# Attention scores made twice, the second time transposed, in a fused attention and mixture-of-experts block

## The edit

Queries and keys are split into three bf16 parts by GpSimd, written to DRAM and read back stacked, so that six products of parts lie on 96 partitions and one bf16 matmul makes one head's scores. These scores serve only for the row maxima. For the first sequence of a pair a matmul adds the causal mask and VectorE reduces a whole bank; for the second, VectorE adds the mask itself. The maxima are split in two, transposed, and copied by DMA into two more rows of the stacked queries. The scores are then made again with keys and queries exchanged, which gives them transposed and with the maximum subtracted; one exponential covers four heads, GpSimd clears the masked half, and fp32 matmuls 32 columns wide multiply by the values and by ones. The output comes out transposed. The pipeline has six stages, PSUM banks are shared in turn, the step orders of all engines are new, ScalarE fetches its tables four times a step instead of twice, and it no longer copies the values out (VectorE does). The step orders are left out of the diff.

```diff
+        q_part = sb("q_part", [P, 3, KC, 2 * P], BF16)
+        k_part = sb("k_part", [P, 3, KC, 2 * P], BF16)
+        QS = sb("QS", [P, H, 2, P], BF16)
+        KS = sb("KS", [P, H, 2, P], BF16)
+        ident_b = sb("ident_b", [P, P], BF16)
+        causal_b = sb("causal_b", [P, P], BF16)
+        vz = sb("vz", [P, 2, KC, 4, 4 * HD])
+        one_z = sb("one_z", [P, 4 * HD])
+        neg_max = sb("neg_max", [P, 2, KC, 4, 2])
+        max_part = sb("max_part", [P, 2, 2, H], BF16)
+        max_row = sb("max_row", [2 * H, 2, P], BF16)
...
+        S_BANK = [0, 2, 1, 0, 0, 2, 1, 2]
+        T_BANK = [1, 0, 2, 0, 0, 2, 1, 0]
+        E_BANK = [5, 5, 6, 5, 5, 6, 5, 6]
+        O_BANK = [7, 7]
+        ROW_BANK = [4, 3]
+        PREP_BANK = [0, 1, 2, 5, 6, 7]
+        MASK_PE = (0, 1, 2, 3)
...
+            def keep_parts(part, dram, split, kept, stacked, p):
+                wait_alone(sp, stacked, 48 * p)
+                for t, value in enumerate((1, 3, 4)):
+                    wait_alone(sp, split, 4 * p + value)
+                    for a in range(KC):
+                        sp.dma_start(dram[t, :, a, :, :].rearrange("d h t -> h d t"), part[:, t, a, :]).then_inc(kept, 16)
...
+            def stack_queries(p):
+                wait_alone(sp, q_kept, 96 * p + 96)
+                wait_alone(sp, st_done, 8 * p)
+                src = rows_of(q_kept_dram)
+                dst = QS[:].rearrange("p h s t -> p (h s t)")
+                width = H * 2 * P
+                sp.dma_start(dst[0:3 * HD], src[0].unsqueeze(0).broadcast_to([3, HD, width])).then_inc(q_stacked, 16)
+                sp.dma_start(dst[3 * HD:5 * HD], src[1].unsqueeze(0).broadcast_to([2, HD, width])).then_inc(q_stacked, 16)
+                sp.dma_start(dst[5 * HD:6 * HD], src[2]).then_inc(q_stacked, 16)
...
+            def stack_maxima(p, s):
+                wait_alone(sp, row_ready, 2 * p + s + 1)
+                wait_alone(sp, st_done, 8 * p - 4 * (1 - s))
+                for t in range(2):
+                    sp.dma_start(QS[PARTS + t:PARTS + t + 1, :, s, :], max_row[t * H:(t + 1) * H, s, :]
+                                 ).then_inc(row_stacked, 16)
...
-            def scores(p, m):
...
-            def transposed_exp(p, u):
...
-            def times_v(p, u):
...
+            def scores(p, u):
+                s, a, m = u // 4, u // 2 % 2, u % 2
+                bank = banks[S_BANK[u]]
                 if u == 0:
...
+                    pe.wait_ge(q_stacked, 48 * p + 48)
+                    pe.wait_ge(k_stacked, 48 * p + 48)
+                if u in MASK_PE:
+                    mm(bank[:, :], ident_b[:], causal_b[:].unsqueeze(1).broadcast_to([P, 4, P]), start=True, stop=False)
+                for g in range(4):
+                    h = 8 * a + 2 * g + m
+                    last = mm(bank[:, g * P:(g + 1) * P], QS[0:PARTS, h, s, :], KS[0:PARTS, h, s, :],
+                              start=u not in MASK_PE, stop=u not in MASK_PE or g == 3)
+                last.then_inc(s_done, 1)
+            def transpose_maxima(p, s):
+                pe.wait_ge(part_step, 4 * p + 2 * s + 2)
+                mm(banks[ROW_BANK[s]][0:2 * H, 0:P], max_part[:, s, :, :], ident_b[:], start=True, stop=True
+                   ).then_inc(row_done, 1)
+            def scores_T(p, u):
+                s, a, m = u // 4, u // 2 % 2, u % 2
+                bank = banks[T_BANK[u]]
+                pe.wait_ge(row_stacked, 64 * p + 32 * s + 32)
+                for g in range(4):
+                    h = 8 * a + 2 * g + m
+                    last = mm(bank[:, g * P:(g + 1) * P], KS[0:PARTS + 2, h, s, :], QS[0:PARTS + 2, h, s, :],
+                              start=True, stop=True)
+                last.then_inc(st_done, 1)
+            def times_v(p, r):
+                s, a = divmod(r, 2)
+                bank = banks[O_BANK[s]]
+                if r == 0:
+                    pe.wait_ge(v_ready, 2 * p + 2)
+                pe.wait_ge(masked, 8 * p + 2 * r + 2)
+                o, z = a * P, (2 + a) * P
+                for m in range(2):
+                    for c0, w in ((o, vz[:, s, a]), (z, None)):
+                        for g in range(4):
+                            l = one_z[:, m * 32:(m + 1) * 32] if w is None else w[:, g, m * 32:(m + 1) * 32]
+                            last = mm(bank[32 * g:32 * g + 32, c0:c0 + P], l, eT[:, 2 * r + m, g, :],
+                                      start=m == 0 and w is not None, stop=m == 1, skip_group_check=True)
                 last.then_inc(pv_done, 1)
...
             def exps(p, u):
...
-            def exp_hi(p, u):
...
+                act.wait_ge(st_done, 8 * p + u + 1)
+                wait(act, pv_done, 4 * p + u // 2 - 3)
+                nc.scalar.activation(eT[:, u, :, :], banks[T_BANK[u]][:, :].rearrange("p (g t) -> p g t", g=4),
+                                     ACT.Exp).then_inc(exp_ready, 1)
+            def rows_out(p, s):
+                act.wait_ge(row_done, 2 * p + s + 1)
+                wait(act, row_stacked, 64 * p - 32 * (1 - s))
+                nc.scalar.activation(max_row[:, s, :], banks[ROW_BANK[s]][0:2 * H, 0:P], ACT.Copy).then_inc(row_ready, 1)
...
             def row_max(p, u):
...
+                s, a, m = u // 4, u // 2 % 2, u % 2
+                bank = banks[S_BANK[u]]
+                wait_alone(dve, s_done, 8 * p + u + 1)
+                if u in MASK_PE:
+                    last = v.tensor_reduce(neg_max[:, s, a, :, m], bank[:, :].rearrange("p (g t) -> p g t", g=4), AX_X,
+                                           ALU.max, negate=True)
+                else:
+                    wait_alone(dve, max_ready, 8 * p + u - 1)
+                    for g in range(4):
+                        last = v.tensor_tensor_reduce(unused[:, u % 2, g, :], bank[:, g * P:(g + 1) * P], causal,
+                                                      -1.0, 3.4e38, ALU.add, ALU.min,
+                                                      accum_out=neg_max[:, s, a, g, m:m + 1])
                 last.then_inc(max_ready, 1)
-            def exp_lo(p, u):
...
-            def normalise(p, u):
...
+            def split_maxima(p, s):
+                nm = neg_max[:, s].rearrange("p a g m -> p (a g m)")
+                dve.wait_ge(max_ready, 8 * p + 4 * s + 4)
+                wait(dve, row_done, 2 * p - (1 - s))
+                v.tensor_copy(max_part[:, s, 0, :], nm).then_inc(part_step, 1)
+                dve.wait_ge(part_step, 4 * p + 2 * s + 1)
+                v.tensor_tensor(max_part[:, s, 1, :], nm, max_part[:, s, 0, :], ALU.subtract).then_inc(part_step, 1)
+            def values_out(p):
+                dve.wait_ge(v_done, p + 1)
+                wait(dve, pv_done, 4 * p)
+                bias = bv_row[:].rearrange("p (x r d) -> p x r d", r=2, d=HD)
+                for s in range(2):
+                    v.tensor_tensor(vz[:, s].rearrange("p a g (r d) -> p (a g) r d", d=HD)[:, :, 0:4:3, :],
+                                    banks[VALUES][:, s * C:(s + 1) * C].rearrange("p (x r d) -> p x r d", r=2, d=HD),
+                                    bias, ALU.add).then_inc(v_ready, 1)
+            def normalise(p, s):
+                bank = banks[O_BANK[s]][:, :].rearrange("p (n a t) -> p n a t", n=2, a=KC)
+                dve.wait_ge(pv_done, 4 * p + 2 * s + 2)
+                v.reciprocal(inv_sum[:], bank[:, 1]).then_inc(inv_ready, 1)
+                dve.wait_ge(inv_ready, 2 * p + s + 1)
+                wait(dve, oTl_ready, p)
+                v.tensor_tensor(oT[:, :, s, :], bank[:, 0], inv_sum[:], ALU.mult).then_inc(o_ready, 1)
...
+            def split_first(p, x, part, rest, ready, kept, done):
+                wait_alone(pool, kept, 96 * p)
+                wait_alone(pool, ready, p + 1)
+                round_to(part[:, 0], x[:]).then_inc(done, 1)
+                pool.wait_ge(done, 4 * p + 1)
+                g.tensor_tensor(rest[:], x[:], part[:, 0], ALU.subtract).then_inc(done, 1)
+            def split_rest(p, part, rest, done):
+                wait_alone(pool, done, 4 * p + 2)
+                round_to(part[:, 1], rest[:]).then_inc(done, 1)
+                pool.wait_ge(done, 4 * p + 3)
+                g.tensor_tensor(part[:, 2], rest[:], part[:, 1], ALU.subtract).then_inc(done, 1)
...
+            def mask(p, u):
+                wait_alone(pool, exp_ready, 8 * p + u + 1)
+                g.affine_select(eT[:, u, :, :], eT[:, u, :, :], pattern=[[0, 4], [1, P]], compare_op=ALU.is_ge,
+                                fill=0.0, base=0, channel_multiplier=-1).then_inc(masked, 1)
```

More of the change, by code:

```diff
@@ L164, in flamingo_block @@
         y = sb("y", [P, 2, C])
-        table = sb("table", [P, 2])
+        table = sb("table", [P, 12])
         banks = [ctx.enter_context(nc.psum_tensor(f"bank{i}", [P, 512], F32)) for i in range(8)]
[L168 to L173, removed]
+        STAGES = 6
+        X_T = 3
+        QUERIES = 4
+        C_T = 4
+        KEYS = 4
+        VALUES = 3
+        O_PROJ = 4
```

(166 more changed lines are left out.)

647 lines of the change are left out of this document (297 added, 350 removed).

## The program it belongs to

```python
def attention(query, key, value, wq, bq, wk, bk, wv, bv, wo, bo):
    q = split(einsum('btc,oc->bto', query, wq) + bq) * HEAD_DIM ** -0.5
    k = split(einsum('btc,oc->bto', key, wk) + bk)
    v = split(einsum('btc,oc->bto', value, wv) + bv)
    scores = where(key_index <= query_index, q @ k.T, neg_inf)
    o = softmax(scores, axis=-1) @ v
    return einsum('btc,oc->bto', merge(o), wo) + bo

def ffn(tokens, gate_w, expert_w, expert_b, combine_w):
    probs = softmax(einsum('bsh,eh->bse', tokens, gate_w))
    top2_w, top2_idx = top_k(probs, 2)
    expert_out = silu(einsum('nh,edh->ned', flat, expert_w) + expert_b)
    mixed = sum(take(expert_out, top2_idx) * top2_w)
    return einsum('bsh,dh->bsd', mixed, combine_w)

x = x + tanh(g_xattn) * attention(layernorm(x), ctx, ctx, ...)
x = x + tanh(g_ffn) * ffn(layernorm(x), ...)
```

## Baseline

| | |
|---|---|
| median of 3 runs | 1267.42 us (1262.98 to 1267.68) |
| the profiled execution | 1264.63 us, span 1262.6 us |
| PE busy | 1128.1 us, 89% |
| DVE busy | 1042.4 us, 83% |
| ACT busy | 909.2 us, 72% |
| POOL busy | 588.6 us, 47% |
| mean granted TensorE clock | 0.904 |

### Its profile

One profiled execution on the slowest core, in us unless ns is written; L12 is line 12 of the kernel. 1 busy time (PEld: TensorE's weight loads), 2 busy tenths in 40 slices (PEclk: granted clock), 3 DMA queues, 4 the chain that ended last, 5 costly groups with the idle time before them and its releaser, 6 DMA issues.

```text
span 1262.6 us, 31410 instructions
## 1 busy us (share of the span) xinstructions
PE 1128.1 (89%) x9014; PEld 981.8 (78%) x9014; DVE 1042.4 (83%) x4009; ACT 909.2 (72%) x2192; POOL 588.6 (47%) x965
## 2 busy tenths in 40 slices
PE   4788899898989999898998989999898999989886
PEld 4677777787877888777787877778787788877774
DVE  4779888878888888988878888887888888898873
ACT  3777767877677777767778676787767777776763
POOL 3554435545444554434555443554544554443410
PEclk8889989989898998989989898998989999898997
DMA  5101101110101110101110010110010111010000
GB/s 155 29 24 35 35 17 33 33 33 17 33 17 33 33 33 17 33 17 33 33 33 25 25 33 17 33 33 29 20 33 17 33 33 33 17 33 10 18 9 17
DMA packets 41836, 37.76 MB, mean 30 GB/s; under 512 B 5320, under 2 KB 41808, under 8 KB 41808
## 3 DMA queue, kind: packets, MB, share of 16 engines
q1 hardware_dynamic: 41808, 37.42, 9.7%
HBM read 29.02 MB, written 8.39 MB: 30 GB/s over the span
## 4 chain that ended last, share of the span: by engine, by line
PE 77%; DVE 10%; issue 9%; ACT 1%; SPq 1%; DVEq 1%; DMA 0%; POOL 0%; ACTq 0%; POOLq 0%
PE bank L428 22%; PE bank L371 13%; PE bank L385 11%; PE bank L362 9%; PE bank L394 9%; PE bank L353 5%; DVE mix L911 2%; PE bank L413 2%; PE bank L492 2%; DVE neg_s L866 2%; PE bank L414 2%; DVE oT_lo L802 2%; DVE o_sum L890 1%; DVE w_nat L827 1%; ACT e_q L626 1%
## 5 line engine op out<-in xcount | busy, mean ns | idle before, releaser
L626 ACT ACTIVATE e_q<-neg_s,neg_max 128x128 f32<-128x128 f32 x1024 | 323.0, 397 | 41.2 <-DVE neg_max L866 41.2
L911 DVE SCALAR_TENSOR_TENSOR mix<-act_e,w_tok,mix 128x256 f32<-128x256 f32 x448 | 265.9, 650 | 4.5 <-ACT act_e L643 4.5
L866 DVE CUSTOM_DVE_ANT_0 neg_s<-bank,cst 128x128 f32<-128x128 f32 x1024 | 230.0, 284 | 13.5 <-PE bank L385 12.1
L873 DVE TENSOR_TENSOR e_lo<-bank,e_hi 128x512 f16<-128x512 f32 x256 | 175.8, 687 | 59.4 <-ACT e_hi L633 58.0
L428 PE MATMUL bank<-ew_hi,x2T_hi 128*128 128x512 f32 x512 | 215.9, 422 | 1.3 <-ACT act_e L643 1.3
L428 PE MATMUL bank<-ew_hi,x2T_lo 128*128 128x512 f32 x512 | 203.2, 397 | 0.0
L428 PE MATMUL bank<-ew_lo,x2T_hi 128*128 128x512 f32 x512 | 202.4, 395 | 0.0
L643 ACT ACTIVATE act_e<-bank 128x512 f32<-128x512 f32 x256 | 152.5, 597 | 60.2 <-PE bank L428 60.2
L1067 POOL TENSOR_SCALAR k_round<-k 128x512 fp32r<-128x512 f32 x32 | 19.9, 621 | 374.8 <-ACT k L689 374.8
L633 ACT ACTIVATE e_hi<-bank 128x512 f16<-128x512 f32 x256 | 152.4, 595 | 37.0 <-PE bank L394 34.2
L394 PE MATMUL bank<-cst,e_q 128*128 128x128 f32 x1024 | 167.6, 290 | 4.3 <-DVE e_lo L873 4.0
(11 more groups left out here) (133 smaller groups left out, 2843.8 us busy)
## 6 DMA issues: line engine op xcount, KB each, us to landing
x_in<-in_x_dram SPq DMA_DIRECT2D x32, 256.0 KB, 2.7
c_in<-in_ctx_dram SPq DMA_DIRECT2D x32, 256.0 KB, 2.8
x_res<-in_x_dram SPq DMA_DIRECT2D x32, 256.0 KB, 2.9
out_dram<-y SPq DMA_DIRECT2D x32, 256.0 KB, 2.2
w_nat<-in_L_ffn_expert_w_dram SPq DMA_DIRECT2D x8, 256.0 KB, 4.5
w_nat<-in_L_xattn_wq_dram SPq DMA_DIRECT2D x1, 256.0 KB, 5.2
w_nat<-in_L_xattn_wk_dram SPq DMA_DIRECT2D x1, 256.0 KB, 5.4
w_nat<-in_L_xattn_wv_dram SPq DMA_DIRECT2D x1, 256.0 KB, 5.6
```

The lines of the kernel that those rows point to most:

```text
L626: last = nc.scalar.activation(e_q[:, u % 4, j, :], neg_s[:, u % 4, j, :], ACT.Exp, bias=neg_max[:, u, j:j + 1], scale=-1.0)
L866: last = v.tensor_tensor_reduce(neg_s[:, u % 4, j, :], S[u % 2][:, j * P:(j + 1) * P], causal, -1.0, 3.4e38, ALU.add, ALU.min, accum_out=n ...
L873: v.tensor_tensor(e_lo[:, u % 2, :, :], TB[:, :].rearrange("p (j t) -> p j t", j=4), e_hi[:, u % 2, :, :], ALU.subtract).then_inc(el_ready, 1)
L911: ins = v.scalar_tensor_tensor(out=mix[:, s, :], in0=term, scalar=w, in1=mix[:, s, :], op0=ALU.mult, op1=ALU.add)
```

## Measured

The kernel now needs 32.3% more time.

The kernel takes 1675.99 us after the change (median of 4 runs, 1673.1 to 1679.49) against 1267.55 us before: a ratio of 1.323, with a 95% interval of 1.3181 to 1.3279. It became slower by 408 us, where 1155 us had been forecast.

A forecast was written before the change was run, and what follows sets the result against it. TensorE was taken as the bound, busy 35.3 of about 39 us per pair. With its work about unchanged (9.6 us out, 9.5 in), 3.5 us fewer waits per pair, less one stage of filling, gave 1155 us, range 1040 to 1310.

The forecast's parts named there:

- slack: ScalarE and VectorE: exponentials, low parts and half of 7.2 us of masked reductions go, leaving both well under TensorE.
- the price of the stacking: Round trip through DRAM: 1.6 MB back per pair, about 5 us plus latency, just coverable by TensorE's other work.
- The cover that was counted on: TensorE's other work between the last transposed and the next first scores, said to just cover the DRAM round trip.
- The rate: DMA speed pricing the round trip: 37.42 MB in 9.7% of 16 engines' span, giving about 5 us per pair.
- TensorE's sum: TensorE's work per pair: 9.6 us go, 9.5 us come, so it stays about the same.
- The rival held to be the strongest: TensorE: 32-column fp32 products run one after another, 14 us instead of 3.5 per pair, kernel about 1420 us.
- 3.5 estimated: TensorE: 64 fp32 products with 32-column weights at 0.22 us, 3.5 us if four column groups run side by side.
- the 0.08 allowed: TensorE: 64 bf16 matmuls of 128 columns at most 0.08 us each, 5 us per pair.
- The gain from fewer waits: TensorE's waits: other engines' slack and work filling the wait behind the output save 3.5 us per pair.
- 5.1 forecast: ScalarE: 10.1 us of exponentials per pair go, perhaps 5 us return as eight bank-wide ones.
- the further stage of filling: Pipeline: one more stage of filling, to be taken off the gain of 3.5 us per pair; no size given.

## Review

### Why the prediction was wrong

The prediction said that TensorE's work would stay the same, that the other engines would gain slack, that 3.5 us of waiting per pair would go, and that the stacking of queries and keys through DRAM, priced at about 5 us plus latency, would hide behind TensorE's other work.

**The main cause.** The step that failed is the last one, the price of the stacking and with it the overlap. From the issue of the first read to landing the stacking took 19.8 us (817.85 to 837.65), not 5 us plus latency, and TensorE waited 11.6 us for it in nearly every pair, 347.5 us in all. The cover that was counted on exists, but is short: the last transposed scores, which still read the stacked tiles, end at 816.5 us, the first read is issued 1.3 us later, and TensorE's other work lasts until 826.1 us, 9.6 us in all. Five us plus a short latency would have fitted in; 1.3 and 19.8 us did not. Two things were mis-sized:

- The queries are read with a broadcast of 3 and of 2 copies as the outermost dimension, and the DMA share fell to 0.20, 0.12 and 0.06 of 16 engines, as with three, two and one of them, while TensorE stood idle. With reads of 48, 32 and 16 different rows, and the same bytes and number of DMAs (but not the right query parts), the kernel took 1377.0 us instead of 1675.99. With the right data read in six DMAs of 16 rows it took 1412.13 us. With the keys brought into the broadcast form as well it took 1919.43 us. So about 299 of the 408 us lost hang on the form of two reads. The Trainium skill says it in "DMA: Bandwidth & Descriptors", in the section "Rules for kernel authors": an outermost dimension smaller than 16, such as a leading broadcast of c copies, confines the DMA to at most c engines. The trace agrees with its shares of 0.20 and 0.12. The expression stood in the diff, and the prediction priced the read by bytes alone.
- The rate was taken as 37.42 MB over 9.7% of 16 engines' span, 305 GB/s. With all 16 engines busy at once on these reads, the trace shows 156 to 197 GB/s, so even spread reads took 10.95 us from issue to landing. With the 1.3 us ahead of them that is more than TensorE's cover, which was 9.5 us there, and 2.7 us of waiting stayed. With the round trip left out after the first pair (and the scores therefore wrong) the kernel took 1241.88 us, 135 us less than with spread reads.

The order on SyncE's queue is a small part of it. Behind the second sequence's maxima it issues two loads and six writes (812.2 to 817.5 us), and only then the reads; but until 816.5 us the reads could not have begun, as the transposed scores still used the tiles. Everything else that is new, the step orders, the shared PSUM banks and the table fetches, is also in the kernel with 1241.88 us, so none of it explains the loss.

**TensorE's sum was nearly right.** 9.6 us out and 9.5 us in had been put down. Its busy time, 1127.2 us against 1128.1, looks the same, but the two were not run at the same clock. Without the round trip, one step (a turn of the pipeline, which does one pair's worth of work) kept TensorE busy for 32.35 us at a clock of 1.00. Before, two successive steps were busy for 69.29 of 75.10 us at clocks of 0.95 and 0.87, and the half-speed stretch looked at lay in busy time (9.00 of 9.00 us busy at 0.50). Taking off the missing clock, 0.05 times 36.3 and 0.13 times 38.8 us, gives an estimate of 31.2 us per step at full clock. So the work grew by about 1 us per pair. The rival held to be the strongest, that the 32-column fp32 products run one after another and cost 14 us per pair, did not come true: 32 instructions, for 16 products, took 1.01 us to the next matmul (805.64 to 806.65), 4.0 us per pair against 3.5 estimated. The Trainium skill gives this for small M in the table "Why this matters for your kernels" of "TensorE: Matmul & The Clock Gate": outputs at different 32-partition slices use different column groups at once; the trace agrees, four groups side by side. The 128-column scores take 0.05 to 0.07 us each at full clock, less than the 0.08 allowed.

**The gain from fewer waits did not come; what was gained came from the clock.** Without the round trip a step is 36.6 us against 37.55 on average before, 1.0 us less, where 3.5 had been estimated. TensorE's waits did not shrink but grew, from 2.9 us per step (5.81 us in the two steps) to 4.2 us, in short pieces for ScalarE, VectorE and the maxima's DMA. The work grew by about 1 us. Against both stand 3.4 us per step (half of 1.8 and 5.0 us, the missing clock just worked out) that before loses to the clock and this kernel does not. So the design without its DRAM traffic is 2% faster than before (1241.88 us against 1266.45), not 9%.

**What idle gaps did to the clock.** After the change, the granted clock fell to 0.50 in the 11.6 us gap and the first matmuls behind it ran at that level; the same work took 35.17 us of a step instead of 32.35. With spread reads it took 34.00 us at a mean clock of 0.96. Of the 4.5 us by which a step with spread reads (41.0 us) exceeds one without a round trip (36.6 us), 2.7 are thus the wait itself and 1.65 slower matmuls. The Trainium skill states in "TensorE: Matmul & The Clock Gate", in the section "Why this matters for your kernels", that idle gaps between bursts of matmuls bring the clock back down; the trace agrees in the gap of 11.6 us. Behind waits of 2.6 us before the change, and of 2.6 and 2.7 us with spread reads, the traces show a half-speed stretch too. The kernel without the round trip, whose longest wait in the step shown is 1.7 us, kept a clock of 1.00. Measured against before, the clock is no part of the loss: before lost more to it (3.4 us per step) than the changed kernel (2.8 us).

**VectorE gained hardly any slack.** The prediction took about 9 us per pair off it, 5.5 us of low parts and half of 7.2 us of masked reductions, and put nothing on it. Its busy time fell by 1.2 us per pair (1042.4 to 1003.9 us). The two reciprocals of 128x256 alone take 3.5 us per pair (111.8 us), and four maxima of a whole bank 2.7 us. ScalarE did gain it: 6.7 us per pair (909.2 to 694.7 us) against 5.1 forecast. TensorE's longest wait without the round trip, 1.67 us, is one for VectorE.

**The masking on VectorE did not matter.** With the mask of all units added by TensorE the kernel took 1681.01 us, ratio 1.3288 (1.3242 to 1.3335) against 1.323 (1.3181 to 1.3279). This was measured with the long wait for the queries in place, and says nothing of a kernel without it.

**Two slips in the sums.** 1155 us is 1267.4 less 32 times 3.5; the further stage of filling that the text takes off the gain is not in it. And 14 us instead of 3.5 per pair would add 336 us and give about 1490 us, not 1420, unless part of it fell into idle time, of which the text says nothing.

**How sure this is.** The form of the reads as main cause is shown in both directions: two kernels without it are faster, one with more of it is slower. That the broadcast reads use just three and two engines is read from the DMA share, not seen engine by engine, and why a single one is left for the last 1.6 us is not shown. The split of the 135 us between rate, queue order and the waits for the writes was not separated, except that the queue holds the first read back by 1.3 us at most. That TensorE's work grew by 1 us is an estimate. The kernels with 1377.0, 1241.88 and 1919.43 us were timed once each; the differences between them and from 1675.99 us are 135 us and more, the spread of a kernel's runs here 7 us. The 25 us between 1241.88 and 1266.45 us rest on that single run too.

### What to carry to other kernels

Price a DMA by how its outermost dimension divides over the DMA engines before pricing it by bytes. A leading broadcast of 2 or 3 copies left most engines idle here, and reading each copy with its own DMA cost only three more issues per pair. When a change puts a transfer into a loop from one iteration to the next, write that loop down link by link (last reader, issue order on the queue, writes, reads, first user) and compare it with what the bounding engine can do meanwhile; busy totals say nothing about it. Busy times of TensorE in two kernels can be compared only together with the clock at which each was run. Taking the transfer out altogether in one run shows at once how much the rest of the design is worth.

### What the runs showed of the hardware that was not expected

- Rows of 8 KB read from DRAM moved at 188 GB/s with all 16 DMA engines busy (a window of the kernel with spread reads), and at 22 GB/s when the share was that of one engine: alone, it moves about twice a sixteenth of the whole.
- A broadcast read also takes longer to issue: 0.79 and 0.66 us on SyncE's queue for three and two copies, against 0.30 and 0.42 us for the same bytes from different rows.
- A reciprocal of 128x256 fp32 elements on VectorE took 1.75 us, some four times as long as a multiplication of the same length (0.42 us).
